# Down projections of the modifier by seven block products, interleaved with the next chunk's up products

## The diff under test

The down projections of the modifier's chunks 8 to 14 (seven of eight, in every round) go by seven block products too. Operand blocks are the four hidden tiles (inner half by batch) and four sums of them; a product is 2 output tiles of 3 matmuls each, in a pair of banks, 42 matmuls for a chunk. VectorE makes the four sums of hidden tiles (`hidden_sum`), seven low parts instead of four, and adds or subtracts each product, 1024 elements wide, into two tiles of `xs`; the products accumulate in banks, so a pair is drained seven times in a chunk. ScalarE makes seven high parts. GpSimd also sums the down weights, so that seven blocks of 256 are split in place of four. The sums are four operations of 128x256 instead of one of 128x512 and two of 128x256. The up weights' loads become two transfers each, in runs of 128 elements. The weight blocks are loaded, split and used in other groups (4+3 instead of 5+2), and TensorE's order is a new interleaving. The last chunk of each round and all of `cms` keep the plain down projection.

```diff
+    def sums(key):   # GpSimd, for A, C and now D
+        pool.tensor_tensor(part(S1), part(S2), part(A22), ALU.add).then_inc(sums_ready, 1)
+        pool.tensor_tensor(part(S3), part(S2), part(A11), ALU.add).then_inc(sums_ready, 1)
+        pool.wait_ge(sums_ready, done + 2)
+        pool.tensor_tensor(part(S2), part(S1), part(A11), ALU.add).then_inc(sums_ready, 1)
+        pool.wait_ge(sums_ready, done + 3)
+        pool.tensor_tensor(part(S4), part(S2), part(A12), ALU.add).then_inc(sums_ready, 1)
...
+            def down_product(r, n, q):
+                pe.wait_ge(w_lo, W_AT[r, "D", n, int(q not in (Q1, Q5, Q6))])
+                pe.wait_ge(h_lo, operand_at(r, n, OPERAND[q]))
+                before = {Q6: Q1, Q7: Q6, Q4: Q7, Q3: Q5, Q2: Q3}
+                if q in before:
+                    pe.wait_ge(added, seven_down_at(r, n, before[q]))
+                elif n > CH:
+                    pe.wait_ge(added, seven_down_at(r, n - 1, Q4 if q == Q1 else Q2))
...
+                for j in range(2):
+                    tile(two[:, j, :], [(ring[:, 0, at + j * P:at + (j + 1) * P], ring[:, 1, at + j * P:at + (j + 1) * P],
+                                         ph_hi[:, tiles, :], ph_lo[:, tiles, :])],
+                         down_done if j else None, start=q in (Q1, Q5, Q2))
...
+            def seven_first(r, n):
+                up(r, n, Q1)
+                up(r, n, Q5)
+                down_product(r, n - 1, Q1)
+                up(r, n, Q6)
+                down_product(r, n - 1, Q5)
+                down_product(r, n - 1, Q6)
+                up(r, n, Q2)
...
+                    elif n < SLOTS - 1:
+                        seven_first(r, n)
+                        down_product(r, n - 1, Q3)
+                        up(r, n, Q3)
+                        down_product(r, n - 1, Q7)
+                        up(r, n, Q7)
+                        down_product(r, n - 1, Q4)
+                        up(r, n, Q4)
+                        down_product(r, n - 1, Q2)
...
+            def seven_add(r, n, q):   # VectorE
+                b, m = DRAIN[q]
+                acc, src = xs[:, b, m:m + 2, :], pair[int(q in (Q5, Q3, Q2))]
+                dve.wait_ge(down_done, seven_down_at(r, n, q))
...
+                elif minus:
+                    done = dve.tensor_tensor(acc, acc, src[:, :, :], ALU.subtract)
+                else:
+                    done = dve.tensor_tensor(acc, src[:, :, :], acc, ALU.add)
...
+            def hidden_sum(r, n, blk):
+                if blk == T1:
...
+                    dve.tensor_tensor(raw[:, 0, :], raw[:, 0, :], raw[:, 2, :], ALU.subtract).then_inc(hid_sum, 1)
...
+            def seven_slot(r, n):   # VectorE, n from 10 to 14
+                split_lo((r, "D", n - 1, 0))
+                seven_add(r, n - 2, Q2)
+                split_lo((r, "A", n, 1))
+                split_lo((r, "D", n - 1, 1))
+                hidden_lo(r, n - 1, T3)
+                hidden_lo(r, n - 1, B21)
+                hidden_lo(r, n - 1, T2)
+                hidden_sum(r, n - 1, T4)
+                seven_add(r, n - 1, Q1)
+                seven_add(r, n - 1, Q5)
+                hidden_lo(r, n - 1, T4)
+                seven_add(r, n - 1, Q6)
+                split_lo((r, "C", n, 1))
+                seven_add(r, n - 1, Q3)
+                hidden_lo(r, n, B11)
+                split_lo((r, "A", n + 1, 0))
+                combine(r, n, C12)
+                seven_add(r, n - 1, Q7)
+                hidden_sum(r, n, T1)
+                combine(r, n, C22)
+                split_lo((r, "C", n + 1, 0))
+                hidden_sum(r, n, T3)
+                seven_add(r, n - 1, Q4)
+                hidden_lo(r, n, T1)
+                hidden_lo(r, n, B22)
+                hidden_sum(r, n, T2)
```

More of the change, by code:

```diff
@@ L23 @@
 BLK = 256
-STAGE_TILES = 19
+STAGE_BLOCKS = 7
+A11, A12, S1, S2, A22, S3, S4 = range(7)
+UP_AT = {A11: 0, A12: 1, S1: 2, S2: 3, A22: 4, S3: 5, S4: 6}
+DOWN_AT = {A11: 0, S2: 1, S1: 2, A12: 3, A22: 4, S3: 5, S4: 6}
+PARTS = {"A": ((0, 4), (4, 3)), "C": ((0, 4), (4, 3)), "D": ((0, 3), (3, 4))}
 BP, CB1, CB2, MB1, MB2 = 0, KT, KT + HID // P, 2 * KT + HID // P, 2 * KT + 2 * HID // P
@@ L54, with ring_of @@
 C22, C12 = range(2)
-RING_A = {Q1: 0, Q2: 1, Q7: 2, Q5: 3, Q6: 4, Q4: 10, Q3: 11}
-RING_C = {Q1: 5, Q2: 6, Q7: 7, Q5: 8, Q6: 9, Q4: 12, Q3: 13}
+UP_ORDER = ((Q1, Q5, Q6, Q2, Q7, Q4, Q3), (Q1, Q5, Q6, Q2, Q3, Q7, Q4))
+DOWN_ORDER = ((Q1, Q5, Q6, Q3, Q7, Q4, Q2), (Q1, Q5, Q6, Q3, Q7, Q2, Q4))
+DRAIN = {Q1: (0, 0), Q2: (0, 0), Q5: (1, 2), Q6: (1, 0), Q3: (1, 0), Q7: (1, 2), Q4: (0, 2)}
+LAST_DRAIN = {(0, 0): Q2, (0, 2): Q4, (1, 0): Q3, (1, 2): Q7}
+FIRST_DRAIN = (Q1, Q5, Q6, Q4)
+RING_GROUP = {("A", 0): 0, ("C", 0): 4, ("A", 1): 8, ("C", 1): 11, ("D", 0): 11, ("D", 1): 14}
 RING_D = 14
 RING = 18
+def ring_of(part):
+    at = {}
+    for q, block in WEIGHT.items():
+        pos = (DOWN_AT if part == "D" else UP_AT)[block]
+        for group, (first, n) in enumerate(PARTS[part]):
+            if first <= pos < first + n:
+                at[q] = RING_GROUP[part, group] + pos - first
+    return at
+RING_A, RING_C, RING_DQ = ring_of("A"), ring_of("C"), ring_of("D")
 B11, B21, T1, B22, T2, T3, T4 = range(7)
@@ L68 @@
 BUILDS = 7
+HID_AT = {B11: 0, B21: 1, T2: 2, B22: 3, T1: 4, T4: 4, T3: 5}
+HID_RAW = {B11: 0, B21: 1, B22: 3, T1: 0, T3: 2, T2: 3, T4: 1}
+HID_TILES = 6
+HID_SPLIT = (B11, T1, B22, T3, B21, T2, T4)
+HID_SUMS = (T1, T3, T2, T4)
 CMS_T = {T1: 2, T2: 3, T3: 4, T4: 5}
@@ L80, with seven, amid, counts @@
 BANK8 = {Q1: 0, Q5: 1, Q2: 2, Q6: 3, Q7: 4, Q4: 5, Q3: 6}
-ORDER8 = ((Q1, Q5, Q2, Q6, Q7, Q4, Q3), (Q1, Q2, Q5, Q6, Q7, Q4, Q3))
-C11_8, U2_8, C12A_8, U3_8, C22_8, C21_8, C12_8 = range(1, 8)
-def counts(first, usual, eighth):
+ORDER8 = ((Q1, Q5, Q2, Q6, Q7, Q4, Q3), (Q1, Q2, Q5, Q3, Q6, Q7, Q4))
+C11_8, U2_8, U2P5_8, C12_8, U3_8, C22_8, C21_8 = range(1, 8)
+def seven(n):
+    return CH <= n < SLOTS - 1
+def amid(n):
+    return CH < n < SLOTS - 1
+def counts(per_slot):
     before, total = [], 0
@@ L123, in down, with seven_down, adapter_down @@
         ops.append((r, "D", n))
+    def seven_down(r, n, group):
+        if group == 0:
+            pieces.append(((r, "D", n), 2))
+        ops.append((r, "D", n, group))
+    def adapter_down(r):
+        plain(r, "d0", 0)
+        plain(r, "d1", 1)
     for r in range(ROUNDS):
@@ L129, in weight_stream @@
         plain(r, "P", 0)
-        for n in range(SLOTS):
+        for n in range(CH):
             if n and n - 1 not in LASTS:
                 down(r, n - 1)
+            up(r, n + 1, 0)
+            if n in LASTS:
+                down(r, n)
+            up(r, n + 1, 1)
+        up(r, CH + 1, 0)
+        for n in range(CH + 1, SLOTS):
+            seven_down(r, n - 1, 0)
+            ops.append((r, "A", n, 1))
+            seven_down(r, n - 1, 1)
+            ops.append((r, "C", n, 1))
             if n + 1 < SLOTS:
                 up(r, n + 1, 0)
[L135 to L143, removed]
+        adapter_down(r)
+        down(r, SLOTS - 1)
+        plain(r, "u0", 2)
         plain(r, "u1", 0)
@@ L220, in build @@
         rinv = place("rinv", [P, GROUP * KT])
-        bank = [ctx.enter_context(nc.psum_tensor(f"bank{i}", [P, 512], F32)) for i in range(8)]
+        bank = [ctx.enter_context(nc.psum_tensor(f"bank{i}", [P, 512], F32)) for i in range(4)]
+        pair = [ctx.enter_context(nc.psum_tensor(f"bank{i}{i + 1}", [P, 2, 512], F32)) for i in (4, 6)]
+        bank += [two[:, j, :] for two in pair for j in range(2)]
         stage_in = [sem(f"stage_in{n}") for n in range(3)]
@@ L327, in comb_at @@
         def comb_at(r, n, which):
-            return r * ROUND_COMBS + COMB_BEFORE[n] + which + 1
+            return r * ROUND_COMBS + COMB_BEFORE[n] + (1 - which if amid(n) else which) + 1
         def comb8_at(r, which):
@@ L347, in load @@
                 at = STAGE_OF[key]
-                dst = stage_down[:, :] if at == 2 else stage_up[at][:, 0:8, :].rearrange("p k n -> p (k n)")
+                runs = stage[at][:, 0:6, :].rearrange("p (g b) n -> p g (b n)", g=2)[:, :, 0:2 * BLK]
                 sp.wait_ge(w_lo, STAGE_FREE[key])
-                sp.dma_start(dst, src).then_inc(stage_in[at], 16)
+                if key[1] in ("A", "C"):
+                    for m in range(2):
+                        sp.dma_start(runs[:, m, :].rearrange("p (k n) -> p k n", n=P),
+                                     src.rearrange("p (k m n) -> p k m n", m=2, n=P)[:, :, m, :]).then_inc(stage_in[at], 16)
+                elif key[1] == "D" and seven(key[2]):
+                    sp.dma_start(runs, src.rearrange("p (k n) -> p k n", k=2)).then_inc(stage_in[at], 16)
+                else:
+                    sp.dma_start(stage[at][:, 0:4, :].rearrange("p k n -> p (k n)"), src).then_inc(stage_in[at], 16)
             def load_attend(r):
@@ L466, in _ @@
             for r in range(ROUNDS):
-                for n in range(1, SLOTS):
-                    if n == CH + 1:
```

(251 more changed lines are left out.)

266 lines of the change are left out of this document (143 added, 123 removed).

## What the kernel has to compute

```python
cms_out = gelu(attn_out @ cW1 + cb1) @ cW2 + cb2 + target_embed
concat = concatenate([attn_out, cms_out], axis=-1)
modifier = gelu(concat @ mW1 + mb1) @ mW2 + mb2
out = clip(x + cms_out + modifier, 0.0, 1.0)
```

## The kernel as it stood

| | |
|---|---|
| median of 3 runs | 2208.55 us (2207.49 to 2209.79) |
| profiled execution | 2210.12 us, span 2208.3 us, granted clock 0.994 |
| TensorE matmul (PE) busy | 2148.6 us (97%), 9424 matmuls |
| VectorE (DVE) busy | 1396.7 us (63%) |
| ScalarE (ACT) busy | 978.4 us (44%) |
| GpSimd (POOL) busy | 404.1 us (18%) |
| chain that ended last | PE 84%, DVE 10%, ACT 2%, issue 2%, DMA 1% |

### Its profile

How to read it: one execution, slowest core, us unless ns; L and a number is a source line. 1 busy time by engine, 2 the same in 40 slices (tenths; PEclk the granted TensorE clock), 3 DMA queues, 4 the chain that set the end, 5 groups by cost and what they waited for, 6 DMA issues and landing times.

```text
span 2208.3 us, 24118 instructions
## 1 busy us (share of the span) xinstructions
PE 2148.6 (97%) x9424; PEld 1762.3 (80%) x9424; DVE 1396.7 (63%) x1823; ACT 978.4 (44%) x1415; POOL 404.1 (18%) x328
## 2 busy tenths in 40 slices
PE   8999999999999999999999999899999999999997
PEld 6888877888778887888877888788887888778884
DVE  4366686554867668554677667745486866854556
ACT  5264434333446444333454544433344544443334
POOL 1002252220001225212000123322100111522200
PEclk9999999999999999999999999999999999999999
DMA  8101111111202111111312111111120211111111
GB/s 297 39 16 52 58 48 58 58 50 59 102 20 92 52 58 58 49 57 39 115 38 86 44 52 67 44 43 58 58 105 19 105 39 62 44 58 58 58 48 39
DMA packets 37122, 137.98 MB, mean 62 GB/s; under 512 B 4352, under 2 KB 4352, under 8 KB 36112
## 3 DMA queue, kind: packets, MB, share of 16 engines
q1 hardware_dynamic: 35424, 130.04, 16.8%
q10 hardware_dynamic: 1232, 6.29, 0.7%
q0 software_dynamic: 352, 0.11, 0.0%
HBM read 123.84 MB, written 12.58 MB: 62 GB/s over the span
## 4 chain that ended last, share of the span: by engine, by line
PE 84%; DVE 10%; ACT 2%; issue 2%; DMA 1%; SPq 0%; ACTq 0%; DVEq 0%
PE bank L484 28%; PE bank L485 28%; PE bank L486 28%; DVE vc L1116 2%; DVE ring L1074 1%; DMA fold_staging<-fold_w 1%; DVE pc L1221 1%; DVE xa L1111 1%; DVE lsum L1379 1%; ACT ring L775 1%; PE bank L743 0%; DVE xs L1384 0%; DVE xs L1337 0%; DVE xs L1369 0%; DVE raw L1303 0%
## 5 line engine op out<-in xcount | busy, mean ns | idle before, releaser
L449 POOL TENSOR_TENSOR stage_up<-stage_up 128x512 f32<-128x512 f32 x92 | 172.4, 1874 | 1582.5 <-DMA stage_up<-cms_w 989.1
L484 PE MATMUL bank<-ph_hi,ring 128*128 128x512 f32 x1104 | 431.2, 391 | 0.8 <-DVE ring L1074 0.8
L486 PE MATMUL bank<-ph_hi,ring 128*128 128x512 f32 x1104 | 429.6, 389 | 0.0
L485 PE MATMUL bank<-ph_lo,ring 128*128 128x512 f32 x1104 | 429.6, 389 | 0.0
L484 PE MATMUL bank<-xa,ring 128*128 128x512 f32 x1016 | 396.8, 391 | 3.4 <-DVE xs L1337 2.1
L485 PE MATMUL bank<-xa,ring 128*128 128x512 f32 x1016 | 396.2, 390 | 0.0
L486 PE MATMUL bank<-xa,ring 128*128 128x512 f32 x1016 | 396.0, 390 | 0.0
L1237 DVE TENSOR_TENSOR raw<-bank,snap 128x512 f32<-128x512 f32 x112 | 77.5, 692 | 414.0 <-PE bank L486 326.2
L926 ACT ACTIVATE ph_hi<-raw 128x512 fp32r<-128x512 f32 x256 | 155.7, 629 | 355.2 <-PE bank L486 352.7
L775 ACT ACTIVATE ring<-stage_up 128x1280 fp32r<-128x1280 f32 (+2 forms) x212 | 196.9, 958 | 135.9 <-PE bank L486 130.7
L1074 DVE TENSOR_TENSOR ring<-stage_up,ring 128x1280 fp32r<-128x1280 f32 (+2 forms) x212 | 229.1, 1105 | 41.7 <-ACT ring L775 41.3
(11 more groups left out here) (149 smaller groups left out, 2821.9 us busy)
## 6 DMA issues: line engine op xcount, KB each, us to landing
stage_up<-mod_w SPq DMA_DIRECT2D x64, 512.0 KB, 4.1
stage_up<-cms_w SPq DMA_DIRECT2D x32, 512.0 KB, 4.5
stage_down<-cms_w SPq DMA_DIRECT2D x32, 512.0 KB, 3.7
stage_down<-mod_w SPq DMA_DIRECT2D x32, 512.0 KB, 3.5
fold_staging<-fold_w SPq DMA_DIRECT2D x16, 512.0 KB, 5.1
stage_up<-folded SPq DMA_DIRECT2D x12, 512.0 KB, 3.4
stage_up<-ada_w SPq DMA_DIRECT2D x12, 512.0 KB, 4.2
folded<-pc ACTq DMA_DIRECT2D x4, 1024.0 KB, 8.0
```

The source lines that it names most:

```text
L449: pool.tensor_tensor(s3_s1, a11_a22, a21, ALU.add).then_inc(sums_ready, 1)
L484: pe.matmul(dst, lh, rh, start=start and n == 0, stop=False, skip_group_check=not start)
L485: pe.matmul(dst, lh, rl, start=False, stop=False, skip_group_check=not start)
L486: done = pe.matmul(dst, ll, rh, start=False, stop=n == last, skip_group_check=not start)
```

## On the chip

Faster: a run takes 1.7% less time than it did.

| | before | after |
|---|---|---|
| median | 2209.17 us | 2171.02 us (2170.21 to 2171.56) |
| ratio | | 0.9828, 95% interval 0.9811 to 0.9845 |
| span of the profiled execution | 2208.3 us | 2168.8 us |
| matmuls | 9424 | 9256 |

The account below looks back on a forecast made before the run. The prediction took TensorE to bound the modifier's slots and summed 2208.5 - 38 (saved matmuls) + 8 (waits in the slots) + 4 (entry into the new scheme) = 2182 us, range 2169 to 2212.

Parts of the forecast that it names:

- The saving: Modifier's slots, bound by TensorE: 168 fewer matmuls in 28 down projections, at 0.225 us each, save 38 us.
- The stalls: Modifier's slots: TensorE waits about 0.3 us per slot on VectorE, some 8 us; the entry adds about 1 us per round.
- the entry into the scheme: Start of the new scheme in each round: TensorE waits about 1 us per round, 4 us in the sum.
- VectorE's load: Modifier's slots: about 10 us more than about 17, so VectorE busy for 26 to 27 of 28.4 us, over 90%.
- The three more low parts: VectorE, per slot: three added low parts at 0.87 us each, 2.6 us.
- The drains: VectorE, per slot: from 8 x 0.69 = 5.5 us to 7 of about 1.24, 8.7 us.
- the four sums of hidden tiles: VectorE, per slot: four added hidden sums of about 0.7 to 0.9 us, 3.2 us.
- the rule behind it: Modifier's slots: VectorE, serving drains in order with little spare time, makes TensorE wait about 0.3 us per slot.
- The strongest way to the other side: Modifier's slots: slowed VectorE operations become the bound, a slot takes 31 us, kernel near 2235 us; slower given 0.12.

## Looking back

### Why the forecast had the direction and the saving right and its stalls wrong

**The saving: right.** The forecast said that TensorE bounds the modifier's slots (a slot is the work on 256 hidden features, numbered 0 to 15 in each of four rounds), and that 168 matmuls fewer at 0.225 us give 38 us. The main cause of the outcome is just that: TensorE was busy without a break in these slots, and has fewer matmuls to do. A slot of 132 matmuls took 29.92 us and one of 126 takes 28.56; the 24 such slots (10 to 15, in four rounds) give 32.6 of the measured 38.15 us (2209.17 to 2171.02). With six matmuls of each chunk issued again and all else of the change kept, the slots took 29.9 us again and the kernel 2206.62, so 35.6 us came back.

**That the whole agrees to 0.1 us is luck.** The product 168 x 0.227 is 38.1 us. But in slot 9, the first with saved matmuls, only 0.4 us of the four rounds' 5.4 arrived, as TensorE waits there for split weights, and slot 8 gained 6.0 us with no matmul saved. Besides the 35.6 us, 2.5 us came from the rest of the change and from noise: with the matmuls put back, the kernel was 3.0 us faster than the kernel before, with an interval of 0.2 to 4.4 us.

**The stalls: the term that was mis-sized.** The forecast added 8 us for TensorE waiting about 0.3 us a slot on a crowded VectorE, and 4 us for the entry into the scheme, and so came to 2182, 11 us too high. Measured in the slots: no wait at all from slot 10 on. At the entry (slots 7 to 9) about 1 us was lost over all rounds, but not because nothing was lost there: slot 7 lost 2.1 us and slot 9 lacked 5.0 of its 5.4, together 1.8 us a round where 1 was forecast. The 6.0 us that slot 8 gained nearly cover it, and the forecast had no term for them. Most of them come from TensorE's clock, which fell to half in slot 8 of two rounds before and in no slot after; why it stays up now was not tested.

**Why the stalls were expected: VectorE's load was sized too high.** It was forecast at 26 to 27 us of a slot of 28.4; it is 23.0. The work before had been scaled from a stretch of 25 us to 17 us a slot, but a whole slot shows 15.5, as a stretch that isn't whole slots counts some work too often. The three more low parts (a low part is what an fp32r high part leaves of a value) were sized at 2.6 us, from a mean of 0.87 us. All seven together (six plain and one negated) take 4.75 us a slot against 3.8 for the four before, so 1.0 us more. The mean fell from 0.96 us in slots 11 to 14 of the kernel before to 0.71: four of its sixteen low parts had taken 1.79 us, each beside a sum of GpSimd, and the others 0.69; after, the longest takes 0.97. The drains, in which VectorE adds a product out of its pair of banks (3.2 us more), and the four sums of hidden tiles (3.1 us) were sized right.

**Was the rule behind it right, that such a load makes TensorE wait?** With five low parts of a chunk computed twice, VectorE was at 26.2 to 27.2 us of a slot, which is the forecast load, and the kernel took 2208.51 us. Slots 10 to 14 lost 0.5 us each, near the 0.3 forecast; the entry, slot 9, lost 6.6 us a round, far over the 1 forecast. So a load of the forecast size, added in this way, takes the whole gain, and most of it at the entry. There three low parts, two of them doubled, stand one behind another in VectorE's order while TensorE is waiting for the last. The repeats also lengthen the chain to each operand; load and chain are not told apart by that run, so whether the load alone would have cost this stays open.

**Why there was no wait: the order keeps the drains out of TensorE's way.** A drain takes 1.22 us. In the changed kernel at least 2.7 us of other products (12 matmuls or more) stand between any two that use the same pair of banks. With one down product moved next to the following one of its pair, and nothing added, TensorE waited 1.41 us in each of 24 slots and the kernel took 2211.75 us. That one change of place costs 40.7 us, more than the seven products save. VectorE's mean load doesn't show this: VectorE sat idle for 3.2 us ahead of the very drain for which TensorE then waited. The next matmul started 1.56 us late in that run, so at the tightest place of the changed order VectorE may be late by some 1.2 us (an estimate, 2.7 less 1.56) before TensorE waits; a larger load uses this up.

**The strongest way to the other side** was a VectorE that bounds the slot, with 31 us a slot and 2235 us. It did not come about: VectorE has 5.5 us to spare in a slot. With all low parts and two splits doubled (a single execution) the slots took 35 to 36.5 us and the kernel 2366.28, worse than VectorE's own 32.4 to 32.8 us would make it. Each engine then waits for the other in turn, and TensorE's granted clock is 0.91 to 0.95; how much is due to which was not measured.

### What to carry to other kernels

Where one engine is busy for the whole of a stage, count its instructions by the distance between their starts; the saving comes out exactly in the slots where the other engines' results are still on time, and not where the engine waits anyway. Whether they are is read from the order: for each buffer used again, what lies between its last use and the next, against the drain's duration plus its signals. Mean load alone says little on that, and the slot where a new scheme begins needs a look of its own, since what is spread over a slot later is bunched there. When a total agrees with a count, add it up by stage too: gains and losses can cancel.

### What the runs showed of the hardware

**GpSimd and VectorE hold each other up in some operations and not in others.** The timeline of the changed kernel in slot 10 (start, duration):

```profile
388.41 1.22 DVE L1455 TENSOR_TENSOR xs<-xs,bank 128x1024 f32<-128x1024 f32 x1 [0.52 <-PE bank L592]
388.66 0.74 POOL L553 TENSOR_TENSOR stage<-stage 128x256 f32<-128x256 f32 x1
...
389.48 0.75 POOL L555 TENSOR_TENSOR stage<-stage 128x256 f32<-128x256 f32 x1
389.55 1.23 DVE L1502 TENSOR_TENSOR raw<-raw 128x512 f32<-128x512 f32 x1
```

And in slot 13, where the two start within 0.01 us of each other:

```profile
475.22 1.29 POOL L555 TENSOR_TENSOR stage<-stage 128x256 f32<-128x256 f32 x1
475.23 0.69 DVE L1502 TENSOR_TENSOR raw<-raw 128x512 f32<-128x512 f32 x1
```

The drain, with one input in a bank, takes its usual 1.22 us beside GpSimd's sum. VectorE's sum of two hidden tiles (L1502), with both inputs in SBUF, takes 1.23 us in slot 10, where GpSimd's sum had begun 0.07 us before it. In the kernel with one down product moved, where no sum of GpSimd runs beside it, it takes 0.68 us. In slot 13 it takes 0.69 us beside GpSimd's sum, and GpSimd's takes 1.29 in place of 0.75. So when the two meet, one of them is held up, and it isn't always VectorE. The Trainium skill, "GPSIMD Engine Reference", in its specifications, says that GpSimd's SBUF interfaces are shared with VectorE, and that contention arises with VectorE instructions that have two SBUF inputs; this trace agrees. The slowed operations are also why a mean over slowed and free ones was a poor price for added ones.

**A wait can cost more than its length.** Busy time of the kernel before in slot 8, where TensorE waited 2.57 and 1.10 us for operands:

```profile
320.00:330.00 10.00, 7.43 (x34) 5.82 (x33) 9.97 (x6) 2.12 (x2) 9.84 (x6) 1.00 0.00 0
330.00:337.00 7.00, 5.90 (x15) 4.18 (x14) 6.93 (x8) 3.97 (x6) 1.40 (x1) 0.51 0.00 0
```

The clock fell behind the first of the two waits: it was 0.51, so 1.2 GHz, for the 7 us from 330, and matmuls started 0.43 us apart in place of 0.227. The Trainium skill, "TensorE: Matmul & The Clock Gate", "Part 1: The HAM clock gate", gives 1.2 GHz for the idle state and 2.4 GHz for the busy one; the rows above agree. The length of one wait doesn't settle it. In the third round the waits of slot 8 were 2.59 and 1.69 us and the clock stayed up; it fell in slot 9, behind a third wait of 2.11 us:

```profile
1392.70:1400.40 7.70, 5.93 (x25) 4.59 (x26) 7.60 (x8) 3.77 (x5) 2.22 (x2) 1.00 0.01 2
1403.90:1409.00 5.10, 5.03 (x15) 4.00 (x16) 4.40 (x8) 4.41 (x8) 0.00 (x0) 0.67 0.35 112
```

(0.67 is the mean of a stretch that is partly at the half clock.)

In the kernel before, slot 8 took 25.9 and 26.3 us in the first two rounds, with the half clock, and 23.9 in the other two, without it. Over all rounds the matmuls at the half clock started some 8 us later than at the full one (an estimate, from the distances between their starts). In the kernel after, the waits in slot 8 are 1.0 and 1.7 us and the clock stays at 1.00 through slots 8 and 9 of every round; that is why more waits in all at the entry cost no more time there. The run with five low parts doubled shows the half clock again: 0.50 behind a wait of 4.6 us in slot 9.
